# Graph network, first two edge sweeps: rows turned by the transposing form, rank rows spread by TensorE

**Profile.** How to read it: one execution, slowest core, us unless ns; L and a number is a source line. 1 busy time by engine, 2 the same in 40 slices (tenths; PEclk the granted TensorE clock), 3 DMA queues, 4 the chain that set the end, 5 groups by cost and what they waited for, 6 DMA issues and landing times. The chain is left out here.

```text
span 6027.2 us, 96273 instructions
## 1 busy us (share of the span) xinstructions
PE 3505.5 (58%) x19621; PEld 2761.9 (46%) x19621; DVE 2479.4 (41%) x4036; ACT 1385.9 (23%) x3059; POOL 3866.2 (64%) x3808
## 2 busy tenths in 40 slices
PE   1368888887399996566666652333333433333335
PEld 1345555555278884465665651323333323333333
DVE  4323333334466665466665664222222222222224
ACT  0112222222144442122222321111111211111111
POOL 2467777777501104777777764777777767777776
PEclk7679999998699997677777875555555655555556
DMA  9779999996399994555565642444444444444443
GB/s 342 223 219 292 296 293 291 296 295 218 69 299 332 333 315 137 151 173 175 165 174 165 175 142 78 126 126 126 126 126 126 118 112 126 126 126 126 126 126 97
DMA packets 812229, 1128.23 MB, mean 187 GB/s; under 512 B 131153, under 2 KB 493254, under 8 KB 808742
## 3 DMA queue, kind: packets, MB, share of 16 engines
q1 hardware_dynamic: 360688, 429.83, 22.8%
q0 software_dynamic: 134688, 305.12, 20.1%
q10 hardware_dynamic: 316704, 391.80, 19.5%
HBM read 688.68 MB, written 438.06 MB: 187 GB/s over the span
## 5 line engine op out<-in xcount | busy, mean ns | idle before, releaser
L1113 POOL DMA_INDIRECT gath<-sender_table,idx x1664 | 1656.8, 996 | 590.3 <-issue 424.8
L1318 DVE TENSOR_TENSOR_SCAN scan<-meta,scan,bank 128x512 f32<-128x512 bf16 x624 | 798.5, 1280 | 2066.2 <-DVEq L1315 2066.2
L1187 PE MATMUL bank<-ident,gath 128*128 128x128 f32 x1664 | 464.1, 434 | 1363.9 <-DMA gath<-sender_table,idx 1363.9
L1523 POOL DMA_INDIRECT gath<-attention_table,idx x832 | 875.0, 1052 | 255.5 <-issue 207.2
L1113 POOL DMA_INDIRECT gath<-joint_table,idx x832 | 850.1, 1022 | 277.7 <-issue 217.6
L1187 PEld LDWEIGHTS bank<-ident,gath 128*128 128x128 f32 x1664 | 297.8, 217 | 1529.9 <-DMA gath<-sender_table,idx 1529.9
L1255 ACT ACTIVATE rows<-bank 128x512 f32<-128x512 f32 x624 | 372.5, 597 | 1237.4 <-ACTq L1253 1205.8
L736 POOL DMA_INDIRECT gath<-scan_rows,end_i x196 | 202.6, 1033 | 664.0 <-ACTq L1443 591.2
L1213 PE MATMUL bank<-ident,scan 128*128 128x128 f32 x2496 | 569.4, 373 | 4.5 <-PEq L1211 4.5
L1213 PEld LDWEIGHTS bank<-ident,scan 128*128 128x128 f32 x2496 | 470.7, 202 | 128.4 <-issue 128.4
L1194 PE MATMUL bank<-ident,gath 128*128 128x128 f32 x1664 | 374.6, 310 | 0.0
(11 more groups left out here) (245 smaller groups left out, 5717.4 us busy)
## 6 DMA issues: line engine op xcount, KB each, us to landing
recv<-receiver_rows SPq DMA_DIRECT2D x624, 256.0 KB
scan_rows<-rows ACTq DMA_DIRECT2D x624, 256.0 KB
attention_scan_rows<-rows ACTq DMA_DIRECT2D x208, 264.0 KB
receiver_rows<-gath ACTq DMA_DIRECT2D x26, 2048.0 KB, 11.1
meta<-edge_meta SPq DMA_DIRECT2D x208, 256.0 KB
factor_rows<-gath ACTq DMA_DIRECT2D x208, 256.0 KB
meta<-edge_meta SPq DMA_DIRECT2D x416, 128.0 KB
gath<-factor_rows SPq DMA_DIRECT2D x208, 256.0 KB
```

Source lines behind the costliest of these rows:

```text
L1113: pool.indirect_dma_start(out=landed[s][:, c, 0:width], out_offset=None, in_=table[:, :], in_offset=bass.IndirectOffsetOnAxis(ap=idx[s][:, ...
L1187: ins = pe.transpose(b[:, c * P:(c + 1) * P], g[:, c, 0:F], ident[:, :])
L1318: chain(v.tensor_tensor_scan(scan[s % 2][:, :], go_on, src, scan[1 - s % 2][:, EB - 1:EB], ALU.add if k == 1 else ALU.mult, ALU.max if k = ...
L1523: pool.indirect_dma_start(out=gath[s][:, c, :], out_offset=None, in_=att_d[:, :], in_offset=bass.IndirectOffsetOnAxis(ap=idx[s][:, c:c + 1 ...
```

**Timings so far.**

| | before |
|---|---|
| median of 3 runs | 6029.78 us (6027.68 to 6043.72) |
| profiled execution, its time and span | 6030.32 us, span 6027.2 us |
| PE busy | 3505.5 us (58%) |
| PEld (weight loads, beside PE) | 2761.9 us (46%) |
| DVE (VectorE) busy | 2479.4 us (41%) |
| ACT (ScalarE) busy | 1385.9 us (23%) |
| POOL (GpSimd) busy | 3866.2 us (64%) |
| DMA | 1128.23 MB, mean 187 GB/s |

**Task.**

```python
# layer 0, over edges
msg_in = concatenate([h[src], h[dst], w[:, None]], axis=1)
msg = relu(msg_in @ W1 + b1) @ W2 + b2
agg = segment_max(msg, dst)
# layer 1, over edges (variables = nodes)
x = concatenate([variables[senders], factors[receivers]], axis=-1)
msg = relu(x @ Wm + bm)
agg = segment_sum(msg, senders)
# after each layer: x = layernorm(x + layer(x)); layers 2 and 3 follow
```

**Modification.** In the first two sweeps the fetched tiles are turned with `is_transpose=True`, and the receiver's product is added on top. In the first sweep the four tiles are turned first, then the edge weight's product goes over the whole bank, then the receiver's. The rank row no longer comes spread over 128 partitions by the DMA: one partition is loaded, a TensorE product with a row of ones spreads it into a bank of PSUM, and VectorE compares from there. In the first sweep the row of bars is still spread by a transfer of its own. The lags of the pieces are changed with it.

```diff
 # edge_phase(1), sync: load
-sp.dma_start(meta[s][:, lo:hi, :], meta_d[lo:hi, part(q, s, SLOTS, EB)].partition_broadcast(P)).then_inc(meta_in[s], 16)
+sp.dma_start(meta[s][0:1, lo:lo + 1, :], meta_d[lo:lo + 1, part(q, s, SLOTS, EB)].unsqueeze(0)).then_inc(meta_in[s], 16)
+sp.dma_start(meta[s][:, lo + 1:hi, :], meta_d[lo + 1:hi, part(q, s, SLOTS, EB)].partition_broadcast(P)).then_inc(bar_in[s], 16)
 # edge_phase(1), tensor: senders
-if k == 1:
-    pe.matmul(b[:, :], w1w[:, :], wrow[s][:, :], start=True, stop=False)
 for c in range(CT):
-    o = b[:, c * P:(c + 1) * P]
-    pe.matmul(o, g[:, c, 0:F], ident[:, :], start=k != 1, stop=False)
-    ins = pe.matmul(o, recv[s][:, c, :], same[s % 2][:, c, :], start=False, stop=k != 1 or c == CT - 1)
+    pe.matmul(b[:, c * P:(c + 1) * P], g[:, c, 0:F], ident[:, :], start=c == 0, stop=False, is_transpose=True)
+pe.matmul(b[:, :], w1w[:, :], wrow[s][:, :], start=False, stop=False)
+for c in range(CT):
+    ins = pe.matmul(b[:, c * P:(c + 1) * P], recv[s][:, c, :], same[s % 2][:, c, :], start=False, stop=c == CT - 1)
 ins.then_inc(e_pre, 1)
+
+def rank_row(q, s):
+    pe.wait_ge(meta_in[s], 16)
+    pe.sem_inc(meta_in[s], -16)
+    pe.wait_ge(e_rank_free, 1)
+    pe.sem_inc(e_rank_free, -1)
+    pe.matmul(rank_ps[s % 2][:, :], ones_row[:, :], meta[s][0:1, 1, :], start=True, stop=True).then_inc(e_rank, 1)
-steps(pe, NB, SLOTS, (0, senders), *[(1, message)] * (k == 1), (3 if expands else 2, turn_back))
+    steps(pe, NB, SLOTS, (0, rank_row), (1, senders), (2, message), (4, turn_back))
 # both sweeps, vector: same_receiver (same[...] or same_ring[...])
-v.wait_ge(meta_in[s], 16)
+v.wait_ge(e_rank, 1)
-v.tensor_tensor(same[s % 2][:, :, :], meta[s][:, 1, :].rearrange("p (c e) -> p c e", e=P),
-                rank_cols[...].unsqueeze(2).to_broadcast([P, CT, P]), ALU.is_equal).then_inc(e_same, 1)
+chain(v.tensor_tensor(same[s % 2][:, :, :], rank_ps[s % 2][:, :].rearrange("p (c e) -> p c e", e=P),
+                      rank_cols[...].unsqueeze(2).to_broadcast([P, CT, P]), ALU.is_equal))
+v.sem_inc(e_rank_free, 1)
+v.sem_inc(e_same, 1)
 # relation_phase, sync: load
-sp.dma_start(meta[s][:, 1:2, :], meta_d[1:2, part(q, s, SLOTS, EB)].partition_broadcast(P)).then_inc(meta_in[s], 16)
-sp.dma_start(meta[s][0:1, 0:1, :], meta_d[0:1, part(q, s, SLOTS, EB)].unsqueeze(0)).then_inc(recv_in[s], 16)
+sp.dma_start(meta[s][0:1, 0:2, :], meta_d[0:2, part(q, s, SLOTS, EB)].unsqueeze(0)).then_inc(meta_in[s], 16)
 # relation_phase, tensor: the same rank_row, and senders and go_row
-pe.matmul(o, factor[s][:, c, :], ident[:, :], start=True, stop=False)
+pe.matmul(o, factor[s][:, c, :], ident[:, :], start=True, stop=False, is_transpose=True)
 ins = pe.matmul(o, recv[s][:, c, :], same_ring[s][:, c, :], start=False, stop=True)
-steps(pe, NB, SLOTS, (0, go_row), (0, senders), (2, turn_back))
+steps(pe, NB, SLOTS, (0, rank_row), (2, go_row), (2, senders), (4, turn_back))
 # relation_phase, vector
-steps(v, NB, SLOTS, (0, same_receiver), (2, reduce))
+steps(v, NB, SLOTS, (0, same_receiver), (3, reduce))
```

More of the change, by code:

```diff
@@ L232, in gnn_program @@
         e_rank = sem("e_rank"); e_rank_free = sem("e_rank_free")
+        bar_in = [sem(f"bar_in{s}") for s in range(SLOTS)]
         e_go = sem("e_go"); e_go_free = sem("e_go_free")
@@ L1085, in edge_phase @@
             marks = {1: (1, 3), 2: (0, 2)}.get(k, (0, 1))
-            pre_ps, msg_ps, back_ps = bank[0:2], bank[2:4], bank[4:6]
+            pre_ps, msg_ps, back_ps, rank_ps = bank[0:2], bank[2:4], bank[4:6], bank[6:8]
             before = started["edge"]
@@ L1214, in turn_back @@
                     ins.then_inc(e_back, 1)
-                steps(pe, NB, SLOTS, (0, senders), *[(1, message)] * (k == 1), (3 if expands else 2, turn_back))
+                if expands:
+                    steps(pe, NB, SLOTS, (0, rank_row), (1, senders), (2, message), (4, turn_back))
+                else:
+                    steps(pe, NB, SLOTS, (0, senders), (2, turn_back))
             def scalar(act):
@@ L1293, in same_receiver @@
                 def same_receiver(q, s):
-                    v.wait_ge(meta_in[s], 16)
-                    v.sem_inc(meta_in[s], -16)
+                    v.wait_ge(e_rank, 1)
+                    v.sem_inc(e_rank, -1)
                     v.wait_ge(e_same_free, 1)
                     v.sem_inc(e_same_free, -1)
-                    v.tensor_tensor(same[s % 2][:, :, :], meta[s][:, 1, :].rearrange("p (c e) -> p c e", e=P),
-                                    rank_cols[:, part(q, s, SLOTS, CT)].unsqueeze(2).to_broadcast([P, CT, P]), ALU.is_equal).then_inc(e_same, 1)
+                    chain(v.tensor_tensor(same[s % 2][:, :, :], rank_ps[s % 2][:, :].rearrange("p (c e) -> p c e", e=P),
+                                          rank_cols[:, part(q, s, SLOTS, CT)].unsqueeze(2).to_broadcast([P, CT, P]), ALU.is_equal))
+                    v.sem_inc(e_rank_free, 1)
+                    v.sem_inc(e_same, 1)
                 def reduce(q, s):
@@ L1306, in reduce @@
                         v.sem_inc(meta_in[s], -16)
+                    if k == 1:
+                        v.wait_ge(bar_in[s], 16)
+                        v.sem_inc(bar_in[s], -16)
                     v.wait_ge({1: e_msg, 2: e_hid}.get(k, e_pre), 1)
@@ L1333, in relation_phase @@
             same_ring = [same[0], same[1]] + [d[:, :].rearrange("p (c e) -> p c e", e=P) for d in den]
-            pre_ps, back_ps, go_ps = bank[0:2], bank[4:6], bank[6:8]
+            pre_ps, rank_ps, back_ps, go_ps = bank[0:2], bank[2:4], bank[4:6], bank[6:8]
             firsts_before, scatters = started["firsts"], started["scatter"]
@@ L1374, in tensor, with rank_row @@
             def tensor(pe):
+                def rank_row(q, s):
+                    pe.wait_ge(meta_in[s], 16)
+                    pe.sem_inc(meta_in[s], -16)
+                    pe.wait_ge(e_rank_free, 1)
+                    pe.sem_inc(e_rank_free, -1)
+                    pe.matmul(rank_ps[s % 2][:, :], ones_row[:, :], meta[s][0:1, 1, :], start=True, stop=True).then_inc(e_rank, 1)
                 def senders(q, s):
+                    pe.wait_ge(recv_in[s], 32)
+                    pe.sem_inc(recv_in[s], -32)
                     pe.wait_ge(e_same, 1)
@@ L1388, in go_row @@
                 def go_row(q, s):
-                    pe.wait_ge(recv_in[s], 48)
-                    pe.sem_inc(recv_in[s], -48)
                     pe.wait_ge(e_go_free, 1)
@@ L1466, in same_receiver @@
                 def same_receiver(q, s):
-                    v.wait_ge(meta_in[s], 16)
-                    v.sem_inc(meta_in[s], -16)
+                    v.wait_ge(e_rank, 1)
+                    v.sem_inc(e_rank, -1)
                     v.wait_ge(e_same_free, 1)
                     v.sem_inc(e_same_free, -1)
-                    v.tensor_tensor(same_ring[s][:, :, :], meta[s][:, 1, :].rearrange("p (c e) -> p c e", e=P),
-                                    rank_cols[:, part(q, s, SLOTS, CT)].unsqueeze(2).to_broadcast([P, CT, P]), ALU.is_equal).then_inc(e_same, 1)
+                    chain(v.tensor_tensor(same_ring[s][:, :, :], rank_ps[s % 2][:, :].rearrange("p (c e) -> p c e", e=P),
+                                          rank_cols[:, part(q, s, SLOTS, CT)].unsqueeze(2).to_broadcast([P, CT, P]), ALU.is_equal))
+                    v.sem_inc(e_rank_free, 1)
+                    v.sem_inc(e_same, 1)
                 def reduce(q, s):
```

**Predicted.** Gathers were taken to bound the first sweep (no gain), TensorE's order the second: net 0.1 to 0.15 us over 208 batches, 20 to 30 us, less about 5 us for pipeline steps; 6005 us, range 5965 to 6042.

**After the run.** Run time went up by 2.6%.

The changed kernel takes 6183.25 us (median of 8 runs, 6176.39 to 6203.54) against 6031.96 us before, measured again beside it: 1.0255 times, 95% interval 1.024 to 1.027. That is 151 us slower.

What follows compares the result with a forecast made beforehand.

Steps and rivals of the forecast that it cites:

- VectorE, at 68%, and ScalarE, at 45%, have room: Second sweep: by their busy shares, VectorE and ScalarE were taken to have time to spare; no cost was given.
- TensorE's order of work sets this pace: Second sweep: TensorE, 98% busy at 2.82 us a batch, was taken as the limit, not the transfers.
- The turned tiles: Second sweep, TensorE: a turned tile takes 0.12 us against 0.22 us; four give back 0.42 us a batch.
- the one-row product: Second sweep, TensorE: the new product costs 0.32 us, partly hidden; with extra semaphore steps, net gain 0.1 to 0.15 us a batch.
- The transfers: Second sweep: the removed broadcast, 128 KB a batch less, buys little by itself; freer transfers can add a little.
- The way to the other side: Second sweep: TensorE's in-order wait for the rank row adds 0.15 us a batch, 31 us: 6061 us; slower overall, chance 0.15.
- The first sweep: First sweep: gathers fill near 5.3 of 5.36 us a batch, so less TensorE work and transfer gain nothing.

**Why the prediction was wrong.**

**The outcome and its cause.** The forecast was 6005 us, a gain of some 25 us; the kernel takes 6183 us, 151 us more than before. The main cause is a wait that the change puts on VectorE in the second sweep: it waits for its comparison to finish, and signals after that, where the comparison had carried the signal itself. With that wait taken out of the second sweep alone (TensorE then goes by the comparison's one signal) the changed kernel took 6039.1 us, the same as the 6036.96 us of the kernel before; with the wait and one signal behind it put into the old kernel, and nothing else, that took 6147.24 us, 110 us more. In the changed kernel the wait and two signals open a gap of 0.67 us between comparison and scan in each of 208 batches, and the second sweep goes from 584.3 to 736.0 us between its first and last scan. Of the 40 us beyond what the wait with one signal does to that sweep, the second signal is 21 us, a longer gap at the loop's branch 7 us, and stretches in which TensorE's granted clock was at its 1.2 GHz level about 12 us, each an estimate from the traces.

**The step that failed: "VectorE, at 68%, and ScalarE, at 45%, have room".** That was read from the busy share. VectorE was busy 1.97 us of a batch, but its own string took 2.72 us of a mean of 2.82 us, since 0.74 us of waits, clears and signals, 1.07 us once in four batches, separate one scan from the next comparison and count as busy nowhere. VectorE had no more than 0.1 us to give, and the diff was never priced on it: the prediction has no term for the `chain(` around the comparison or for the second signal.

**The step beside it: "TensorE's order of work sets this pace".** The argument was that in the second sweep TensorE was busy 98% and did 744 instructions in 100 us whether or not other transfers ran. The second half speaks against the transfers as the limit, but not against VectorE. With the transposing form alone TensorE's busy share fell from 98% to 84%, and the second sweep went only from 584.3 to 571.8 us. VectorE's string and TensorE's order ran nearly level, VectorE's a little below; taking work from TensorE alone could bring only the small difference.

**The turned tiles.** The prediction had 0.12 us for each, where a plain product took 0.22 us, and so 0.42 us a batch off TensorE; that size was good: with the form alone, TensorE's busy time fell from 98% of 2.82 us to 84% of 2.76 us, 0.45 us a batch. On the kernel's time the form alone was worth 25 us (6012.41 against 6036.96 us), just what was predicted for the whole change. That likeness is luck: the prediction took 0.42 us a batch for the form and gave most of it back for the one-row product, which the kernel with the form alone doesn't have; and half of the 25 us lies in the second sweep's trace, while the other half isn't placed.

**The transfers.** That the 128 KB less a batch to transfer would buy little fits the runs. With VectorE's wait taken out of the second sweep, the transfers' share there was 85 to 88%, where it had been 97%, and the kernel took 6039.1 us, as before. The smaller transfer wasn't tried alone.

**The way to the other side.** The prediction named one: TensorE waits in order for the rank row of a batch two ahead, 31 us and 6061 us. With VectorE's wait taken out of the second sweep such waits are there, 15.1 us between 1750 and 2150 us. They probably eat what the transposing form gives, as that kernel's second sweep took 583.3 us and the one with the form alone 571.8 us; the new order wasn't tried alone. They are not the 151 us.

**The first sweep.** That it would gain nothing from less work on TensorE was supported by a full gather engine, and the kernel after shows no gain in it: 1131.0 us against 1112.7 us in the profiled executions. Its 18.3 us more are matched by 18.3 us less in the third sweep, in which nothing was changed, and in the changed kernel with VectorE's wait out of both sweeps, and out of the second alone, it measured 1104.5 and 1135.0 us at times of the kernel 2 us apart. So those 18 us carry no cause here.

**What to carry to other kernels.**

Before calling an engine free, measure its cycle from its own timeline, start to start, gaps with it: waits, clears and signals between two operations can hold an engine at 68% busy on the critical path. When an operation gets a second consumer to tell, look for a consumer that learns it already (here TensorE knew from the comparison's one signal that the bank was free), rather than have the engine wait for its own operation and signal twice. In a diff, price each new wait for one's own result by what the queue did meanwhile: the gap was 0.57 to 0.67 us a time here.

**What was not expected of the hardware.**

A wait of VectorE for its own finished operation, with one signal behind it, opened a gap of 0.57 us a batch on the path, and with two signals 0.67 us, though each of these instructions is recorded as 21 ns. The Trainium skill reports in "VectorE: DVE Perf Modes", under "The DRAIN you can't avoid", that a signal after each of eight copies added nothing to their time; here the wait and the signals as instructions of their own did add time, by the measured 110 us over 208 batches.

The comparison took 0.69 us both from 16-bit values in SBUF and from 32-bit values in PSUM: the new source cost nothing.

TensorE's granted clock was lower in parts of the second sweep after, though TensorE had less to do. Of the nine stretches at the 1.2 GHz level some 100 us hold more than others; this one did 494 instructions of TensorE, where 1800 to 1900 us had 512 at a mean clock of 0.97:

```profile
2300.00:2400.00 100.00, 79.73 (x494) 58.30 (x493) 54.56 (x56) 35.86 (x56) 0.00 (x0) 0.91 0.65 218
```

The clock was 1.00 in the same sweep before, with TensorE busy 98%, and also in the old kernel with VectorE's wait put in, with TensorE busy 83%. Between two such stretches, from 1786 to 1863 us, TensorE was busy 75% of the time, with an idle stretch of about 0.65 us in most batches. A faster clock would have been worth the 12 us estimated above; what made the clock fall wasn't tried.
